# A graph network on one core: two gathers open at a time in three kinds of pass

### Which function is being tuned?

```python
# relation, 3 layers
msg = jax.nn.relu(h_in[src] + relv[rel])
s = jax.ops.segment_sum(msg, dst, num_segments=n_nodes)
red = s / jnp.maximum(cnt, 1.0)[:, None]
return red @ W.T + b
...
# sage, 3 layers
msg = h[src]
summed = jax.ops.segment_sum(msg, dst, num_segments=n)
neigh = summed / jnp.maximum(deg, 1.0)[:, None]
return h @ Ws.T + neigh @ Wn.T + b
...
# path, 1 layer
g0 = f0[i]
g1 = f1[i]
me = jnp.concatenate([m0a, m0b, m1a.reshape(E, 96), m1b.reshape(E, 96)], axis=-1)
n = jax.ops.segment_sum(me, j, num_segments=N) * (1.0 / np.sqrt(NUM_NEIGHBORS))
```

### What does the change do?

Each of the sixteen chunk slots gets a semaphore of its own instead of one per block slot. Before it issues gather c, GpSimd waits until gather c-2 has landed. The consumer waits for the four semaphores of its block in turn. The same edit is made in all three streams (relation, sage, path); the sage one is shown.

```diff
+def rows_landed(eng, sems, b):
+    for k in range(KT):
+        eng.wait_ge(sems[b.s4 * KT + k], (b.t4 + 1) * 16)
+
+def two_open(pool, sems, c):
+    if c >= 2:
+        pool.wait_ge(sems[(c - 2) % 16], (c - 2) // 16 * 16 + 16)
...
-        self.gin, self.hin, self.stored, self.tstored = (q.sems(n, 4) for n in ("rows_in", "own_in", "stored", "turned_stored"))
+        self.gin = q.sems("rows_in", 4 * KT)
+        self.hin, self.stored, self.tstored = (q.sems(n, 4) for n in ("own_in", "stored", "turned_stored"))
...
                 c = g * KT + k
+                two_open(pool, self.gin, c)
                 pool.indirect_dma_start(self.G[:, g % 4, k, :], None, kn.st[self.l], bass.IndirectOffsetOnAxis(kn.idx[:, c:c + 1], 0),
-                                        bounds_check=bound, oob_is_err=False).then_inc(self.gin[g % 4], 16)
+                                        bounds_check=bound, oob_is_err=False).then_inc(self.gin[c % 16], 16)
...
         def turn(b):
-            landed(pe, self.gin, b, 0, 16 * KT)
+            rows_landed(pe, self.gin, b)
```

More of the change, by code:

```diff
@@ L1598, in __init__ @@
         self.pw = [q.ps(f"w{j}") for j in range(2)]
-        self.gin, self.ohin, self.pin = (q.sems(n, 4) for n in ("rows_in", "kinds_in", "before_in"))
+        self.gin = q.sems("rows_in", 4 * KT)
+        self.ohin, self.pin = (q.sems(n, 4) for n in ("kinds_in", "before_in"))
         if l < 2:
@@ L2053, in __init__ @@
         self.pw = [q.ps(f"w{j}", 2) for j in range(2)]
-        self.gin, self.stored = q.sems("rows_in", 4), q.sems("placed", 4)
+        self.gin, self.stored = q.sems("rows_in", 4 * KT), q.sems("placed", 4)
         self.uin, self.bin_ = q.sems("weights_in", 2), q.sems("base_in", 2)
@@ L2146, in dots @@
         def dots(b):
-            landed(v, self.gin, b, 0, 16 * KT)
+            rows_landed(v, self.gin, b)
             here(self.uin, b)
```

### What does the profiler show before the change?

The page is one execution under the profiler, slowest core; times in us unless marked ns, Lnnn a source line. Parts: engine busy times, 40 slices in busy tenths (PEclk is TensorE's granted clock), DMA queues, the critical chain, the costliest instruction groups (busy, mean ns, idle before and its releaser), DMA issues. The chain is left out here.

```text
span 7775.2 us, 104120 instructions
## 1 busy us (share of the span) xinstructions
PE 4518.7 (58%) x24047; PEld 3692.8 (47%) x24047; DVE 3969.0 (51%) x11854; ACT 3098.5 (40%) x9921; POOL 2865.2 (37%) x2760
## 2 busy tenths in 40 slices
PE   5214565187419751975188449767676656576443
PEld 5204554176317640764176338545454444465433
DVE  0203354088509760977087663466675333344654
ACT  1001154077519750976087441344475212233111
POOL 0170155610360036002700000567654656432776
PEclk9957787598759875988598555566677656666665
DMA  9416798265426442645254334345554655443432
GB/s 80 86 27 179 214 263 231 70 202 166 130 64 211 150 139 55 207 159 146 65 185 168 93 110 130 114 139 159 154 166 154 203 156 168 132 128 119 126 116 89
DMA packets 1084590, 1098.87 MB, mean 141 GB/s; under 512 B 281033, under 2 KB 743931, under 8 KB 1083428
## 3 DMA queue, kind: packets, MB, share of 16 engines
q1 hardware_dynamic: 943252, 915.90, 37.1%
q0 software_dynamic: 90944, 180.06, 9.6%
q10 hardware_dynamic: 50196, 0.80, 1.8%
HBM read 528.86 MB, written 571.06 MB: 141 GB/s over the span
## 5 line engine op out<-in xcount | busy, mean ns | idle before, releaser
L2271 POOL DMA_INDIRECT H<-gat_rows,src_i x784 | 789.6, 1007 | 1791.7 <-POOLq L78 1075.0
L1887 POOL DMA_INDIRECT s_G<-sage_rows,src_i x588 | 590.5, 1004 | 603.4 <-PE s_t L1897 310.4
L1669 POOL DMA_INDIRECT r_G<-rel_rows,idx x392 | 440.3, 1123 | 260.8 <-issue 106.4
L2450 PE MATMUL p_M<-Wg,p_hT 128*128 128x132 f32 x2352 | 369.0, 305 | 261.9 <-issue 131.6
L2507 DVE SCALAR_TENSOR_TENSOR p_res<-p_M,p_rr,cg 128x132 f32<-128x132 f32 x1176 | 334.2, 346 | 355.7 <-remote 312.6
L1903 PE MATMUL s_o<-s_hT,Ws 128*128 128x512 f32 x294 | 275.4, 1036 | 369.6 <-DVE s_sT L2004 268.9
L2450 PEld LDWEIGHTS p_M<-Wg,p_hT 128*128 128x128 f32 x2352 | 322.4, 210 | 308.7 <-issue 294.5
L1581 DVE TENSOR_TENSOR_SCAN s_agT<-same_run,s_agT,s_t 128x512 f32<-128x512 f32 (+1 forms) x144 | 184.1, 1278 | 396.7 <-PE s_t L1897 346.7
L2308 POOL DMA_INDIRECT H<-gat_rows,dst_i x196 | 196.1, 1001 | 514.9 <-POOLq L78 348.4
L1189 PE MATMUL d_S<-ones,d_sqT 128*128 128x1 f32 x1568 | 246.5, 278 | 221.6 <-DVE d_ve L1264 221.6
L1189 PEld LDWEIGHTS d_S<-ones,d_sqT 128*128 128x128 f32 x1568 | 237.0, 231 | 261.9 <-issue 205.5
(11 more groups left out here) (450 smaller groups left out, 13951.7 us busy)
## 6 DMA issues: line engine op xcount, KB each, us to landing
gat_rows<-p_res SPq DMA_DIRECT2D x294, 264.0 KB
sage_rows<-p_pl_s SPq DMA_DIRECT2D x294, 256.0 KB
gat_rows<-d_res SPq DMA_DIRECT2D x147, 264.0 KB
d_hs<-gat_rows SPq DMA_DIRECT2D x147, 256.0 KB
s_hT<-sage_slots_t SPq DMA_DIRECT2D x147, 256.0 KB
edge_weights<-mlp_U SPq DMA_DIRECT2D x49, 640.0 KB
tp_U<-edge_weights SPq DMA_DIRECT2D x49, 640.0 KB
gat_rows<-x_x SPq DMA_DIRECT2D x98, 272.0 KB
```

The costliest lines, as they stand in the source:

```text
L1669: pool.indirect_dma_start(self.G[:, g % 4, k, :], None, table, bass.IndirectOffsetOnAxis(index[:, c:c + 1], 0), bounds_check=bound, oob_is ...
L1887: pool.indirect_dma_start(self.G[:, g % 4, k, :], None, kn.st[self.l], bass.IndirectOffsetOnAxis(kn.idx[:, c:c + 1], 0), bounds_check=boun ...
L2271: pool.indirect_dma_start(kn.H[:, c, 0:width], None, table, bass.IndirectOffsetOnAxis(index[:, c:c + 1], 0), bounds_check=bound, oob_is_er ...
L2450: mm = pe.matmul(self.pM[self.bank(b, j)][:, k // 2, (k % 2) * TW:(k % 2 + 1) * TW], self.hT[l][:, b.s2, k * P:(k + 1) * P], kn.Wg[:, l, : ...
```

### How fast was the old version?

| | |
|---|---|
| median of 3 runs | 7783.36 us (7761.04 to 7790.25) |
| the profiled execution's own time | 7777.05 us |
| its span in the trace | 7775.2 us |
| busy: TensorE / VectorE / ScalarE / GpSimd | 58% / 51% / 40% / 37% |
| GpSimd's idle time before the sage gathers | 603.4 us, of which 310.4 us ended with TensorE's transposes (112 waits) |
| GpSimd's usual gap from the end of one gather's issue to the next | 0.30 us |
| DMA engines' busy share in the three sage passes | 62%, 49%, 39% |

### What did the forecast say?

The prediction took GpSimd's issue to bound the path pass, and landing time plus about 0.3 us to limit gather pairs after the change. Sage +170, relation +45 and +80, path +40 made +335, rounded to +320: 8100 us, range 7850 to 8450.

### What happened to the run time?

The kernel now needs 2.7% more time.

With the change the kernel takes 7986.9 us, the median of 8 runs (7978.94 to 8000.23), against 7783.7 us (8 runs) before: the ratio is 1.0267, 95% interval 1.0252 to 1.0282, so 203 us slower. The profiled execution took 7989.78 us, its span is 7987.9 us, 212.7 us above the span of before.

The account below looks back on a forecast made before the run.

Parts of the forecast that it names:

- nothing is added to move: All gather streams: the change adds nothing to move and takes nothing away; it ties gather c to gather c-2's landing.
- landing time plus about 0.3 us: All gather streams: a pair cannot repeat sooner than one gather's issue-to-landing time plus about 0.3 us to issue again.
- the lookahead over late landings: GpSimd's gathers: issuing up to sixteen ahead had covered late landings, and the change removes that; no separate size given.
- 2.6 + 0.3 = 2.9 us: Quiet stretch: landing at most 2.6 us after issue, plus about 0.3 us to issue again; estimated mean landing 3.6 us.
- the landing bound to the traffic beside it: Gathers: landing takes at most 2.6 us in a quiet stretch, 6.3 us where sage's loads run beside it.
- sage 170: Sage passes: 4.4 us a pair against 3.82, +0.58 x 294 = +170 us.
- relation 125: Relation passes: first +0.45 x 98 = +45 us, the other two +0.4 x 196 = +80 us.
- path 40: Path pass: each block's third gather waits for the first, +0.8 us x 49 = +40 us.
- the waits for TensorE don't cancel the slow landings: Sage passes: they wait for TensorE half of the time without cancelling slow landings, so 4.4 us a pair was taken.
- a loop of 3.9: Gather pairs: mean landing of 3.6 us gives a 3.9 us loop, against 2.94, 3.4 and 3.82 us before.
- The strongest way to the other side: Whole kernel: fewer open gathers keep landings near 2.6 us, waits are met, 7740 us; faster by over 0.5%: chance 0.08.

### Why the prediction of a slowdown was right, and its size too large

**The main cause.** The change makes GpSimd wait for landings that it used to run ahead of. Without the limit, and with all the new semaphores and waits kept, the kernel took 7781.78 us, as before (ratio 0.9999); with two gathers open 7986.9; with four open 7786.02, as before; with one open 9713.45. So the limit costs the 203 us, and it costs them because two gathers do not span a landing: two issues take 2.60 us at the usual 1.30, while with one open a gather took about 2.8 us from issue to next issue in a quiet stretch, and 3.00 to 3.55 us on average in the relation and sage passes. Four issues take 5.2 us and span most landings. GpSimd's waits for landings before the sage gathers show it: 385.3 us with two open, 19.9 with four. With two open a pair took longer still than a single gather did with one open (3.35 against 3.00 us in the first relation pass, 4.11 against 3.55 in the first sage pass). How much of that comes from landings being uneven, how much from the second gather in flight, and how much from the other transfers that a faster pass issues in the same time, no run separates.

**What the prediction had right.** It said that nothing is added to move, that the pair of gathers would repeat at landing time plus about 0.3 us, and that the lookahead over late landings goes: 7986.9 us lies in its range, and the kernel got slower as forecast. Its time from issue to landing and back to issue in a quiet stretch, 2.6 + 0.3 = 2.9 us, is close to the 2.82 to 2.88 us measured with one open. It also had the landing bound to the traffic beside it. That was shown: the first sage pass with two open took 421.4 us with the 256 KB load per block that only this pass has, and 367.1 with that load cut to 2 KB (its sums left undivided), and GpSimd's waits for landings in it fell from 175.6 to 119.6 us; without the limit the pass took 337.0 and 336.0. The sum has no term for the four waits per block, and they cost nothing that showed. They come with one semaphore per slot, for which the Trainium skill's page "DMA: Bandwidth & Descriptors", section "Why a DMA increments its semaphore by 16 and not by 1", gives a reason: when two DMAs in flight share a semaphore, early completions of the later one can fill the count of the earlier. No run here shows that.

**The step that failed: the size of the terms.** The prediction summed +335 us (sage 170, relation 125, path 40), rounded to +320; 203 were measured. All three terms were too large. From the first gather of a kind to its last the traces show +116, +105 and +12, together 233; the boundaries outside these spans and the earlier start gave 20 us back, which leaves the 212.7 us between the two profiled spans.

- *Sage, +170 against +116.* The prediction divided one span by 588 gathers, 3.82 us a pair, and took 4.4 for all of them. The three passes are unlike. From first to last gather, over 195 steps, the first two ran at 3.06 and 3.08 us a pair, close to GpSimd's bare issue of 2.60, and went to 4.11 and 3.59 with the limit. The third ran at 4.62 and stayed at 4.60: TensorE holds it (205.1 of the 310.4 us that GpSimd waited for TensorE lie in that one pass), and late landings there use time that GpSimd waited anyway: its waits for TensorE in that pass fell from 205.1 to 136.2 us, while 87.6 us of waits for landings came in. That the waits for TensorE don't cancel the slow landings, as the prediction had it, was wrong for this pass, and the 4.4 us were above what the second pass took as well.
- *Relation, +125 against +105.* The first two passes lost 38 and 67 us between their first and last gather, the third 6: there 86.6 us of waits for TensorE made way for 94.0 us of waits for landings. A pair took 3.35, 3.65 and 3.72 us with the limit; the estimate had been a loop of 3.9. That this term came out so near is partly luck. By the prediction's own loop the first pass should have paid 0.96 us a pair (3.9 less 2.94), +94 us; it used 0.45 without a reason, and 0.39 was measured. For the other two it used one average, which hides that one pays and the other does not.
- *Path, +40 against +12.* The prediction put 0.8 us on each of the 49 blocks, for the third gather's wait for the first; no row gives that figure. GpSimd did wait 57.0 us for landings before 73 of the 196 gathers; but its usual 0.30 us gap is part of such a wait, so the idle time before these gathers grew by 35 us (59.5 to 94.7, pass start left out), while the idle time before the scatters shrank by 13 (96.0 to 82.9) and the issues themselves by 13 (436.7 to 423.8 busy).

**What the prediction left out.** The ring of sixteen slots had let GpSimd finish each pass early and then idle until the others had drained it. With the limit that idle time falls, for one from 37.74 to 19.89 us between the first two sage passes, so of the 102.3 us that the gathers of the first sage pass lost, 84.4 reach the pass. Over all seven passes the gathers lost 274 us from first to last, and the six boundaries between passes gave back 57 of them. Only a comparison from pass start to pass start shows the net loss.

**The strongest way to the other side**, that fewer open gathers would let the rest land sooner and every wait be met, did not happen with two open: GpSimd waited 385.3 us for landings before the sage gathers, and in every pass but the third sage pass a pair took longer than before. Even with one open the mean was 3.00 us or more.

### What carries over to other kernels?

In this kernel a limit on open transfers was free where that many issues take longer than most landings, and cost time where they don't: four were enough and two were not (three was not measured). Price such a limit with the landing time under the traffic of each pass, not with the quiet one, and only in the passes where the issuing engine sets the pace; the two passes here that waited most for TensorE absorbed it. Cut a trace by pass before dividing a span by a count, since an average over an issue-bound and a TensorE-bound pass prices neither.

### What did the runs show of the hardware that was not expected?

- Sixteen open gathers were more than this kernel needed: with four open the time is that of before within 0.2% (0.9992 to 1.0017), although the first two gathers of the first sage pass took 5 to 7 us from issue to landing with two open. This concerns open gathers and not the ring: it kept its sixteen slots in every run, and a smaller ring was not measured.
- A plain load of 256 KB per block cost the first sage pass nothing that shows while sixteen gathers could be open (327.5 and 337.0 us with it, 336.0 without) and 54 us while two could.
- In the second sage pass, which took 369.1 us in place of 335.1, TensorE's mean granted clock was 0.58 of full speed in place of 0.62, and its busy time 216.1 us in place of 203.5 for the same 686 instructions. In the passes that lost time this is beside the path: GpSimd's waits for TensorE fell, in the relation passes from 96.4 to 7.4 us and in the first two sage passes to none.
